# Expert outputs gathered inside the tile loop behind one computed wait, with all shared-expert blocks in front of the loop

## What was changed

- **Shared blocks.** All eight up blocks and all eight down blocks run in front of the loop. Up 0 is put ahead of the OUT1 matmuls of batch 1, 1 and 2 behind them, 3 behind ROUTE, 4 to 6 behind the rank matmuls, 7 between table matmuls 5 and 6, the down blocks ahead of table matmuls 18 and 26. They use more PSUM banks. All products are GpSimd's. ScalarE copies the down results to H; the loop waits for that (`s_she`). The second load of weights goes. Tokens of batch 0 are sent to DRAM ahead of the expert weights.
- **Token gathers** get a ring of RING = 24 buffers, the further 16 in VA; the ninth waits for the normalised weights (`s_wk`), as VA holds operands of these. `weights(1)` moves behind the token table.
- **Expert outputs** get 32 buffers CG (8 in the dead attention weights, 24 in the ring, where output j waits until its buffer's last token tile is turned). VectorE reduces the slot table to the last tile with tokens, rounded up to fours; GpSimd loads it and waits once for so many stores.
- **Mixing** is in pairs of token tiles, the two interleaved; ScalarE normalises tiles 0 to 5 and GpSimd adds them to X, VectorE does 6 and 7. Eight stores of X.
- **y_dram** is filled with zeros by one DMA in the opening; the first exponential waits for it.

```diff
-SHARED_AT = {OUT1 + TB: (0, 1), ROUTE + 1: (2,)}
-SILU_AT = {NORM6: (0, 1), ROUTED_EXP: (2,)}
+SHARED_AT = {OUT1: (0,), OUT1 + TB: (1, 2), ROUTE + 1: (3,)}
+SILU_AT = {NORM6: (0, 1), TURN3: (2,), ROUTED_EXP: (3,)}
+UP_BANK = (0, 2, 4, 0, 2, 0, 2, 0)
+UP_AFTER = {3: 0, 4: 1, 5: 3, 6: 4, 7: 5}
+DOWN_BANK = (6, 4, 2, 3)
...
+        XGR = [XG[:, r, :] for r in range(U)] + [vf[:, r * D:(r + 1) * D] for r in range(RING - U)]
+        CG = [wqf[:, r * D:(r + 1) * D] for r in range(6)] + [wo_sb[:, r, :] for r in range(KT)] + \
+             [XGR[(NTILE - RING + r) % RING] for r in range(RING)]
...
 @block.sync
+            sp.wait_ge(s_zero, 1)
+            sp.dma_start(y_dram.rearrange("(n p) d -> p n d", p=P),
+                         PR[:, 1, 0, 0:D].unsqueeze(1).broadcast_to([P, NTILE, D])).then_inc(s_zeroed, 16)
...
 @block.gpsimd
-            for u in range(LEFT):
+            for u in range(2 * NSB):
                 shared_gate(u)
...
             for i in range(NTILE):
-                if i >= U:
-                    pool.wait_ge(s_tx, i - U + 1)
+                if i == U:
+                    pool.wait_ge(s_wk, 1)
+                if i >= RING:
+                    pool.wait_ge(s_tx, i - RING + 1)
...
-            pool.wait_ge(s_tx, NTILE)
-            for r in range(4):
-                pool.wait_ge(s_st[r], 16 * NTILE // 4)
-            for n in range(NC):
-                if n >= U:
-                    pool.wait_ge(s_mx, n - U + 1)
+            pool.wait_ge(s_last, 1)
+            for j in range(NC):
+                k, c = TOPK1 - 1 - j % TOPK1, j // TOPK1
+                if j == 0:
+                    _, stored = nc.values_load_multi_w_load_instructions(
+                        TABS[0:1, 0:1], engines=[mybir.EngineType.Pool], min_val=16, max_val=16 * NTILE // 4, ...)
+                    for r in range(4):
+                        pool.wait_ge(s_st[r], stored[0])
+                    pool.tensor_tensor(unread[:, k:k + 1], unread[:, k:k + 1], unread[:, k:k + 1], ALU.add)
+                if j >= OWN:
+                    pool.wait_ge(s_tx, NTILE - RING + j - OWN + 1)
+                n = c * TOPK1 + k
+                pool.indirect_dma_start(out=CG[j], out_offset=None, in_=y_dram, ...).then_inc(s_yg[c], 16)
+            for c in range(NT - 2):
+                pool.wait_ge(s_hn, c + 1)
+                pool.tensor_tensor(X[:, c, :], X[:, c, :], H[:, c, :], ALU.add).then_inc(s_tfin, 1)
...
 @block.tensor
-            shared_up(3)
+            for u in (4, 5, 6):
+                shared_up(u)
             for n in range(NC):
+                if n == 6:
+                    pe.wait_ge(s_tmax, 1)
+                    pe.transpose(bank(7)[0:TOPK1, 2 * P:3 * P], tmax[:, :], ident[:, :]).then_inc(s_tmps, 1)
+                    shared_up(7)
+                if n == 18:
+                    for c in range(TB):
+                        shared_down(c)
+                if n == 26:
+                    for c in range(TB, NT):
+                        shared_down(c)
...
-            for u in range(LEFT, LATE):
-                shared_up(u)
...
-            pe.wait_ge(s_sg, LATE)
+            pe.wait_ge(s_she, NT // 2)
...
 @block.scalar
+            for g in range(NT // 2):
+                sc.wait_ge(s_sd, g + 1)
+                did(sc.activation(H[:, 2 * g:2 * g + 2, :]..., bank(DOWN_BANK[g]), ACT.Copy), s_she)
...
 @block.vector
-                if step == ROUTED_EXP:
+                if step == ROUTED_EXP and b == 0:
...
+                if n == 2:
+                    did(dv.tensor_reduce(tmax[:, :], hi..., AX.X, ALU.max), s_tmax)
...
+            dv.wait_ge(s_tmps, 1)
+            did(dv.tensor_reduce(tlast[:, :], bank(7)[0:TOPK1, 2 * P:3 * P], AX.X, ALU.max))
+            did(dv.tensor_scalar(tlast[:, :], tlast[:, :], 1.5, 0.25, ALU.add, ALU.mult))
...
+            did(dv.tensor_scalar(TABS[:, :], tlast[:, :], -MAGIC, 16.0, ALU.add, ALU.mult), s_last)
+            dv.wait_ge(s_rex, B)
+            weights(B - 1)
...
+            for g in range(NT // 2):
+                pair = (2 * g, 2 * g + 1)
+                for q in range(TOPK1):
+                    for c in pair:
+                        n = c * TOPK1 + TOPK1 - 1 - q
+                        if q == 0:
+                            dv.wait_ge(s_yg[c], 16 * TOPK1)
+                        else:
+                            dv.wait_ge(s_mx, 2 * (TOPK1 * g + q) + c % 2 - 1)
+                        did(dv.scalar_tensor_tensor(out=H[:, c, :], in0=CG[c * TOPK1 + q], scalar=wk[:, n:n + 1], in1=H[:, c, :],
+                                                    op0=ALU.mult, op1=ALU.add), s_mx)
```

More of the change, by code:

```diff
@@ L74 @@
 NBODY = NTILE // U
+RING = 24
+OWN = NT
 MAGIC = 12582912.0
@@ L232, in build @@
         odd = sb("odd", [P, 2, NTILE])
+        tmax = sb("tmax", [P, TOPK1])
+        unread = sb("unread", [1, TOPK1])
+        tlast = sb("tlast", [TOPK1, 1])
+        TABS = sb("TABS", [TOPK1, 1], i32)
+        nmean = sb("nmean", [P, NT])
+        nb = sb("nb", [P, NT])
         TABG = sb("TABG", [1, NTILE + 2 * U], i32)
@@ L321, in build @@
         s_gt = sem("s_gt")
-        s_gt2 = sem("s_gt2")
-        s_gx = [sem(f"s_gx{r}") for r in range(U)]
+        s_gx = [sem(f"s_gx{r}") for r in range(RING)]
         s_tx = sem("s_tx")
@@ L333, in build @@
         s_st = [sem(f"s_st{r}") for r in range(4)]
-        s_yg = [sem(f"s_yg{r}") for r in range(U)]
+        s_yg = [sem(f"s_yg{c}") for c in range(NT)]
         s_sd = sem("s_sd")
+        s_she = sem("s_she")
+        s_zero = sem("s_zero")
+        s_zeroed = sem("s_zeroed")
+        s_wk = sem("s_wk")
+        s_tmax = sem("s_tmax")
+        s_tmps = sem("s_tmps")
+        s_last = sem("s_last")
+        s_hn = sem("s_hn")
         s_mx = sem("s_mx")
-        s_fin = sem("s_fin")
         s_tvar = sem("s_tvar")
@@ new lines, in _ @@
+            pool.wait_ge(s_last, 1)
[3 more added lines that the diff above has]
+                    _, stored = nc.values_load_multi_w_load_instructions(
+                        TABS[0:1, 0:1], engines=[mybir.EngineType.Pool], min_val=16, max_val=16 * NTILE // 4,
+                        skip_runtime_bounds_check_because="a slot's tile is one of the tiles")
+                    for r in range(4):
[4 more added lines that the diff above has]
+                n = c * TOPK1 + k
+                pool.indirect_dma_start(out=CG[j], out_offset=None, in_=y_dram,
@@ L798, in shared_up, with shared_down @@
                         w0 = (part * KT + kt) * P
-                        mm = pe.matmul(bank(2 * (u % 2) + part), w[:, w0:w0 + P], XT[:, u // NSB, kt, :],
+                        mm = pe.matmul(bank(UP_BANK[u] + part), w[:, w0:w0 + P], XT[:, u // NSB, kt, :],
                                        start=(kt == 0), stop=(kt == KT - 1))
                 mm.then_inc(s_gu, 1)
+            def shared_down(c):
+                if c % TB == 0:
+                    pe.wait_ge(s_gt, NSB * (c // TB + 1))
+                for n in range(NSB):
+                    mm = pe.matmul(bank(DOWN_BANK[c // 2])[:, c % 2 * D:(c % 2 + 1) * D],
+                                   SACT[n][c // TB][:, c % TB * P:(c % TB + 1) * P], WSD[:, n, :],
+                                   start=(n == 0), stop=(n == NSB - 1))
+                if c % 2:
+                    mm.then_inc(s_sd, 1)
             def after1(b, step):
@@ L1180, in _ @@
                 after1(1, step)
-            for u in range(3, LATE):
+            for u in range(4, 2 * NSB):
                 shared_silu(u)
+            for g in range(NT // 2):
+                sc.wait_ge(s_sd, g + 1)
+                did(sc.activation(H[:, 2 * g:2 * g + 2, :].rearrange("p t c -> p (t c)"), bank(DOWN_BANK[g]), ACT.Copy), s_she)
             def step(i, m):
@@ L1727, in _ @@
-            finish(NT - 1)
+                did(dv.tensor_tensor(X[:, c, :], X[:, c, :], H[:, c, :], ALU.add), s_tfin2)
 _ORDER = ["x", "rms_w", "wqkv0", "bqkv0", "wo0", "bo0", "wrd0", "up0", "wqkv1", "wo1", "lvec", "router1", "rbias1",
```

143 lines of the change are left out of this document (55 added, 88 removed).

## The computation

```python
logits = flat @ router_w                                   # 1024 tokens, 64 experts
_, topk_idx = jax.lax.top_k(logits + router_bias, 4)
...                                                        # comb: normalised softmax scores of the 4
g = jax.nn.silu(jnp.einsum('nd,edf->nef', flat, wg)); u = jnp.einsum('nd,edf->nef', flat, wu)
routed = jnp.einsum('ne,nef,efd->nd', comb, g * u, wd)     # F = 64
sg = jax.nn.silu(jnp.einsum('nd,sdh->nsh', flat, swg)); su = jnp.einsum('nd,sdh->nsh', flat, swu)
shared = jnp.einsum('nsh,shd->nd', sg * su, swd)           # 2 shared experts of 256
return (routed + shared).reshape(b, t, d)
```

## Where the time went without the edit

| what | us |
|---|---|
| median of 3 runs (649.77 to 654.11) | 650.36 |
| the profiled execution, its own time | 648.67 |
| its span, first to last instruction | 646.9 |
| busy in it: PE / DVE / ACT / POOL | 467.8 / 341.4 / 234.8 / 179.5 |
| mean granted TensorE clock, share of full | 0.811 |

### Its profile

How to read it: one execution, slowest core, us unless ns; L and a number is a source line. 1 busy time by engine, 2 the same in 40 slices (tenths; PEclk the granted TensorE clock), 3 DMA queues, 4 the chain that set the end, 5 groups by cost and what they waited for, 6 DMA issues and landing times.

```text
span 646.9 us, 8796 instructions
## 1 busy us (share of the span) xinstructions
PE 467.8 (72%) x2581; PEld 296.1 (46%) x2581; DVE 341.4 (53%) x1150; ACT 234.8 (36%) x473; POOL 179.5 (28%) x275
## 2 busy tenths in 40 slices
PE   1876759888786377779376868676669999999410
PEld 1433334433442245326245524443348888886300
DVE  5376684555434672523536136149726766663545
ACT  2222134332554164544235645342033443430215
POOL 5111012211232031321002322111165555504751
PEclk9897765555987598986868877878599999999775
DMA  6000010000000000000000300499035555533332
GB/s 201 16 2 1 8 42 0 2 1 1 0 1 2 0 2 0 17 2 0 1 0 1 99 0 2 152 390 302 7 91 158 163 161 163 163 98 123 105 103 68
DMA packets 29766, 42.82 MB, mean 66 GB/s; under 512 B 3616, under 2 KB 21024, under 8 KB 29728
## 3 DMA queue, kind: packets, MB, share of 16 engines
q1 hardware_dynamic: 25120, 29.74, 13.5%
q0 software_dynamic: 4608, 12.59, 7.4%
HBM read 31.83 MB, written 10.49 MB: 65 GB/s over the span
## 4 chain that ended last, share of the span: by engine, by line
PE 55%; DVE 21%; ACT 8%; issue 7%; POOL 5%; another core or an unknown queue 2%; DMA 2%; SPq 0%; DVEq 0%; ACTq 0%; POOLq 0%
PE PSUM L657 10%; PE PSUM L957 8%; PE PSUM L601 5%; PE PSUM L630 5%; PE PSUM L947 4%; PE PSUM L782 3%; PE PSUM L671 3%; DVE st L1236 2%; POOL QP L583 2%; PE PSUM L938 2%; PE PSUM L607 2%; DVE H L1246 2%; PE PSUM L594 2%; PE PSUM L818 1%
## 5 line engine op out<-in xcount | busy, mean ns | idle before, releaser
L1047 ACT ACTIVATE PR<-PSUM 128x1024 f32<-128x1024 f32 (+1 forms) x96 | 82.1, 880 | 83.1 <-PE PSUM L671 82.8
L536 POOL TENSOR_SCALAR_AFFINE_SELECT PR<-PR 128x256 f32<-128x256 f32 x128 | 52.9, 428 | 177.1 <-ACT PR L1047 176.4
L1317 DVE CUSTOM_DVE_ANT_0 XN<-PSUM,XN 128x128 f32<-128x128 f32 (+3 forms) x128 | 58.1, 489 | 48.4 <-PE PSUM L630 48.1
L573 POOL DMA_INDIRECT QP<-tokens,tok_of x64 | 60.8, 950 | 56.1 <-PE PSUM L938 24.1
L657 PE MATMUL PSUM<-PR,VA 128*32 128x256 f32 (+3 forms) x512 | 60.1, 566 | 12.1 <-DVE XT L1366 9.7
L957 PE MATMUL PSUM<-arena,QP 128*128 x256 | 66.0, 380 | 3.5 <-ACT QP L1196 3.5
L671 PE MATMUL PSUM<-QT,KTr 32*128 32x384 f32 (+7 forms) x256 | 53.0, 450 | 12.8 <-ACT PR L1047 10.2
L630 PE MATMUL PSUM<-KTr,QT 32*128 32x128 f32 (+3 forms) x128 | 43.4, 536 | 14.6 <-DVE mx L1317 14.2
L957 PEld LDWEIGHTS PSUM<-arena,QP 128*128 128x128 f32 x256 | 48.2, 190 | 10.6 <-issue 4.2
L404 POOL TENSOR_TENSOR QP<-QK,QP 128x128 f32<-128x128 f32 (+1 forms) x16 | 9.5, 591 | 148.2 <-ACT QP L397 80.2
L601 PE MATMUL PSUM<-wq_sb,XT 128*128 128x512 f32 x64 | 40.7, 771 | 6.6 <-DVE QK L1298 4.0
(11 more groups left out here) (238 smaller groups left out, 821.9 us busy)
## 6 DMA issues: line engine op xcount, KB each, us to landing
arena<-in_wgu SPq DMA_DIRECT2D x4, 2048.0 KB, 15.7
expert_outputs<-QP SPq DMA_DIRECT2D x64, 128.0 KB
arena<-in_wd SPq DMA_DIRECT2D x2, 2048.0 KB, 16.6
wq_sb<-in_wqkv SPq DMA_DIRECT2D x2, 768.0 KB, 5.4
X<-in_x SPq DMA_DIRECT2D x2, 512.0 KB, 4.6
QP<-in_wsgu SPq DMA_DIRECT2D x1, 1024.0 KB, 5.4
tokens<-XN SPq DMA_DIRECT2D x2, 512.0 KB, 12.8
QP<-tokens,tok_of POOLq DMA_INDIRECT x64
```

What stands on the lines that cost most here:

```text
L536: ins = pool.affine_select(diag, diag, [[0, 2], [1, P]], ALU.is_ge, 0.0, base=0, channel_multiplier=-1)
L573: pool.indirect_dma_start(out=XG[:, i % U, :], out_offset=None, in_=h_dram, in_offset=bass.IndirectOffsetOnAxis(ap=tok_of[:, i:i + 1], axis=0)
L1047: did(sc.activation(PR[:, n % PSLOTS, 2 * half:2 * half + 2, 0:WIDTH[chunk]], PSUM[:, 2 * half:2 * half + 2, 0:WIDTH[chunk]], ACT.Exp, sca ...
L1317: did(dv.tensor_tensor_reduce(MSK[m % 2][:, 0:nk], o[:, 0:nk], MASKQ[:, S - nk:S], op0=ALU.add, op1=ALU.max, scale=1.0, scalar=NEG, accum_ ...
```

## Timing with the edit

Run time went down by 3.8%.

| what | us |
|---|---|
| kernel after, median of 4 runs (626.46 to 637.5) | 631.74 |
| kernel before, beside it, median of 4 (649.77 to 654.11) | 651.42 |
| ratio, with its 95% interval | 0.9619 (0.9556 to 0.9681) |
| profiled execution of after: its time, span, mean clock | 627.19, 625.5, 0.813 |
| forecast | 624.0 (617 to 636) |

Faster, as forecast, and inside the range. Both kernels have executions some 12 to 15 us apart that differ in the granted clock, 0.78 to 0.80 against 0.81 to 0.82, and the ratio sets only after's two at 0.813 and 0.814 (mean 626.8 us) against all four of before (mean 651.7 us, which is where its executions with the lower clock lie); the two medians alone give 0.970. So from here on kernels are compared by stages and at like clocks as well as by medians.

What follows compares the result with a forecast made beforehand. TensorE bounds the loop to 583 us, then collecting expert outputs sets the end. First output gather 567.0, last 605.8, plus 13.3: span 619.1; profiled 620.9, median 622.6; some 1.4 for waits: forecast 624 us, range 617 to 636.

Steps and rivals of the forecast that it cites:

- Where the gathers may start: Output gathers wait for 48 stores instead of 64; tile 47's copy at 561.36 plus 5.18 gives first gather at 566.5.
- part 4: Ahead of the tile loop, shared blocks add TensorE work; table done at 472.4, loop net +0.5 us, bounds −2 to +28.
- How they run: Output gathers with 32 buffers: 38.8 us first to last start instead of 44.6, −5.7; 10.66 us stop and eight-buffer limit gone.
- rival (b): Output gathers beside loop and mixes issue slower, up to a quarter microsecond each: 8 us, giving 631 us; chance 0.09.
- rival (a): ScalarE's unexplained 3.75 us stop near the loop's head stays: +3.3, giving 627 us; chance 0.20.
- The end: From the last output gather's start to the span's end: 13.3 us, where it was 12.9.
- Ending 4 us before the last pair does, so at nothing: In the tail, GpSimd's adds of tiles 0 to 5 take 4.5 us but are hidden, costing nothing.
- With ups and downs filling 442 to 473, I take the full clock: TensorE ahead of the loop keeps clock 1.00; if its 27.8 us of blocks all ran at half clock, bound +28.
- rival (c): Half clock in one batch of shared blocks ahead of the loop: +6.9 us, giving 631 us; chance 0.08.
- The opening: The DMA of 8.4 MB of zeros is done by 84 us, before the first exponential: cost 0, bounds 0 to +10.
- Rival (e): Zeros go slowly in the opening, delaying the first exponential; at 75 GB/s the time is about 659 us; chance 0.02.
- rival (d): The register holds the full count, so output gathers start at 589.9; time 645.5 us; chance 0.03.

Runs made afterwards that it cites:

- e1_all64: Kernel after, register bounds asserted, with the output gathers waiting for the stores of all 64 tiles; median of 4 runs 660.52 us.
- b1_mark: Kernel before, with a 1-element memset on VectorE between a mix's waits for the gathered rows and the shared block; median of ten runs 650.4 us.
- control: Kernel after, with the bounds of the loaded register value asserted on GpSimd instead of assumed; median of 10 runs 638.29 us, profile 626.53.
- e6_adds_dve: Kernel after, with the last additions of token tiles 0 to 5 on VectorE instead of GpSimd; median of 12 runs 639.29 us.
- e4_table_first: Kernel after, with the first four down blocks right behind up block 7 and the last four behind the whole token table; median of 4 runs 624.41 us.
- e8_ring8: Kernel after, with each token gather waiting for the turning of tile i-8 instead of i-24, buffers still 24; one run, 641.16 us.
- e11_front_alone: Kernel after, with output gathers waiting for all 64 stores and the last four down blocks behind the token table; one run, 650.61 us.

## Looking back

### Why the prediction was right, and where not

The forecast of the median missed by 631.74 − 624 = 7.7 us. The profiled span missed by 625.5 − 619.1 = 6.4 us, in three terms of the sum: the first output gather at 570.6 instead of 567.0 (+3.6), the collecting 40.5 instead of 38.8 (+1.7), the end 14.4 instead of 13.3 (+1.1).

1. *Where the gathers may start.* Right in kind: tile 47's store, not tile 63's, and e1_all64 prices it at 22.5 us. From the copy to the gather it took 3.16 us and not 5.18 (−2.0), for a reason that is not shown. The rest of the +3.6 is part 4's.
2. *How they run.* The pace of 1.25 us holds but for five issues of 1.14 to 1.67 us while VectorE mixes. That is rival (b), at 1.7 us instead of 8 (624 + 8 would be 632, not 631), and not new: before has 40.2 us in b1_mark, with issues of up to 1.89. The Trainium skill ("GPSIMD Engine Reference", 1. Specifications) names VectorE instructions with two SBUF inputs as contenders for GpSimd's interface; the mixes are such, and most gathers ran beside them at 0.95 us all the same, so here the rule costs little. The step that failed is *"where it was 44.6: −5.7. The 10.66 us stop goes from this chain, and so does the limit of eight"*: the stop was one execution's, and the limit cost nothing, since eight buffers take 40.2 us without the stop and 32 take 40.5. The only other profile of before has neither the stop nor the 3.75 us that I feared as rival (a). By b1_mark's stage (204.4 − 195.6) 8.8 of my 27.8 us were no property of the kernel, by the neighbours at like clock 11. The shortest executions are 634.84 us before and 626.46 after, and the medians over all, 650.1 of 52 and 637.7 of 14 (after with its control), differ by 12.4 us, 1.9%. The 3.8% of the result came from few executions, compared at unlike clocks.
3. *The end.* *"Ending 4 us before the last pair does, so at nothing"* failed: GpSimd's additions lay on VectorE's last mixes (4.36 us for seven; 2.86 in e6_adds_dve). I had allowed up to 4.1 for the mixes, for another reason. The landing of 2.8 was right. But the old end that I compared with, 12.9 us, was that of the execution with the stop, where VectorE lagged behind the gathers. Without it before needs 9.1: one mix stands behind the last landing, where the pairs put seven and a second tile's statistics and norm. I priced this part of the change at 0.4 us; it costs 5.3. The sum for after did not suffer, since it was built from its own terms.
4. *In front of the loop.* The ranks at 440.8 against a forecast of 441.2 (442.5 − 1.3), by the filled hole and 3.62 us of projection. Then the failing step: *"With ups and downs filling 442 to 473, I take the full clock"*, and the one-hots at 462.5. VectorE was late by 3.4 (its last one-hot ended at 465.9). Four of its instructions beside GpSimd's products account for that: they took 1.28, 1.09, 1.36 and 0.94 instead of 0.30, 0.25, 0.30 and 0.19, about 3.6 more. TensorE took its matmuls in the order of the program, so behind up 7 it stood waiting for one-hots up to the 18th and fell to half clock (0.54 in 460.9 to 464.1). The table ended at 476.9 instead of 472.4. A second idle of 5.6 us, which I had in my own numbers (472.4 to 477.3) but did not put through the clock as the earlier trace rows shows it, halved the loop's first tiles: tile 3's ups at 489.19 against 483.4. That is rival (c)'s mechanism, at two other places, and e4_table_first removes both for 10.0 us. I also never asked whether the order itself, downs inside the table, was dear. It was the largest thing in the change that could be had.
5. *The opening.* Right: landed 26 us after its issue, and twice the bytes are hidden too. Rival (e) falls; rival (d) is e1_all64, and the wait bites.

So that the forecast was hit is in part luck. The gain that I counted, 27.8 us of span, started from an execution with a stop and measured 21.4; at like clocks and without the stop it is 7 to 11. The time after came within the range because it was added up from undisturbed terms, with 6.4 us of too little cost in the front and tail, and the range was wide enough for that. The direction and its mechanism were sound: e1_all64 and e8_ring8 confirm the chain that they rest on.

### What to carry to other kernels

Before a single stop in a profile enters a sum, hold the profiled execution's time and clock against other executions: one that is 11 us above its neighbours at the same clock carries an event, not a cost. When work is moved in front of a stage to clear the tail, place it where the engine would otherwise wait, not ahead of what the next stage waits for, and put every idle stretch of TensorE through the clock as a cost on what follows it. Count what stands behind the last bytes to land, in the old order and in the new: mixing in pairs put seven mixes there instead of one. And price a change by its parts: without the overlap of 22.5 us all the rest of this one gains nothing (e11_front_alone) or loses (e1_all64).

### What was unexpected in the hardware

- GpSimd's 128x512 f32 product (1.26 us) holds certain VectorE instructions until it ends: fp16 one-hots of 0.30 us took 1.28 and 1.36, a bf16 one of 0.25 took 1.09, an f32 one-input instruction of 128x32 0.71 where its like takes 0.18. Two-input f32 mixes beside indirect gathers kept 0.48 us.
- The attention phase, unchanged code, has a clock of 0.60 to 0.66 in 93 to 200 us from one execution to the next, and its last exponential falls between 406.3 and 420.5 us. The Trainium skill ("TensorE: Matmul & The Clock Gate", Part 1: The HAM clock gate) says that the number of matmuls run cold when a kernel starts varies between its runs, and puts that ramp at under 1% of a typical span. Here it is not the start but the middle that varies, and by more: b1_mark, which is before with a marker, has 635.99 to 654.83 us in ten runs, 3%.
- The first token gather took 1.95 to 1.97 us in all twelve profiles of the changed kernel and its variants, 1.12 and 1.13 in the two of before; no run was aimed at it.
